# A bidirectional Mamba mixer: gate projection moved back, x product in chunks, one convolution chunk on TensorE

## The diff under test

`z` of the first gate chunk goes to the end of the prelude's list of products, and its Silu from the prelude to unit 1, behind the second direction's Silu. The x product waits for each Silu in turn and not for all three. The last chunk of the second direction's convolution is no longer made by ScalarE and VectorE: ScalarE copies the raw product to SBUF (`keep_raw`), GpSimd makes four diagonal matrices of taps, TensorE multiplies by them (`convolve`) between the dt products and `z`, and ScalarE adds the bias behind the exponential of dt (`keep_conv`). `raw` and `tap_diag` lie in buffers that are idle then. In the diff, the hunk that only declares four semaphores is left out.

```diff
--- before.py
+++ after.py
@@ -472,9 +472,11 @@
 
 
 Y_BANK, B_BANK, C_BANK, IN_BANK = (0, 6), 2, 3, 4
-PRELUDE = ([("u", d, c) for d in range(2) for c in range(CH)] + [("z", 0, 0), ("xd", 0, 0)] + [("dt", 0, c) for c in range(CH)])
+PRELUDE = ([("u", d, c) for d in range(2) for c in range(CH)] + [("xd", 0, 0)] + [("dt", 0, c) for c in range(CH)] + [("z", 0, 0)])
 
 READERS = {"u": "v", "z": "a", "xd": "v", "dt": "av"}
+BY_PE = ("u", 1, CH - 1)
+TAPS = 4
 
 LAZY = ([("z", 0, 1), ("z", 0, 2), ("xd", 1, 0)] + [("dt", 1, c) for c in range(CH)] + [("z", 1, c) for c in range(CH)])
 LAZY_BANK = 6
...
@@ -507,7 +509,7 @@
             return (job(*what) + 6) % 8
 
         def freed(j, engine):
-            return sum(engine in READERS[kind] for kind, _, _ in PRELUDE[:j + 1])
+            return sum(engine in READERS[what[0]] for what in PRELUDE[:j + 1] if what != BY_PE)
 
         def chunk(tile, c):
             return tile[:, c * T:(c + 1) * T]
@@ -586,8 +588,8 @@
                             at = (2 * d + part) * 2 * DI + col
                             last = nc.tensor.matmul(out, mem.in_wT[:, at:at + 128], mem.hT[:, part, :], start=part == 0, stop=part == 1)
                     elif kind == "xd":
-                        pe.wait_ge(silu_done, (d + 1) * CH)
                         for k in range(CH):
+                            pe.wait_ge(silu_done, d * CH + k + 1)
                             at = (d * CH + k) * XD
                             last = nc.tensor.matmul(out[0:XD], mem.xproj_wT[:, at:at + XD], chunk(mem.u[d], k), start=k == 0, stop=k == CH - 1)
                     else:
@@ -699,15 +701,28 @@
                     elif k < (1 + CH) * NBLK:
                         out_product(0, *divmod(k - NBLK, NBLK))
 
-                for j in range(len(PRELUDE)):
+                def convolve():
+
+                    pe.wait_ge(taps_made, TAPS)
+                    pe.wait_ge(raw_kept, 1)
+                    out, raw = images(bank(mem, job_bank(*BY_PE), T)), images(mem.raw)
+                    for k in range(TAPS):
+                        last = nc.tensor.matmul(out[:, :, 0:M - k], mem.tap_diag[:, k * 128:(k + 1) * 128], raw[:, :, k:M],
+                                                start=k == 0, stop=k == TAPS - 1, skip_group_check=True)
+                    last.then_inc(conv_made, 1)
+
+                for j in range(len(PRELUDE) - 1):
                     project(j)
+                convolve()
+                project(len(PRELUDE) - 1)
 
                 for c in range(2):
-                    pe.wait_ge(act_freed, freed(job("dt", 0, c), "a"))
-                    pe.wait_ge(ve_freed, freed(job("dt", 0, c), "v"))
+                    pe.wait_ge(act_freed, freed(job("dt", 0, c + 1), "a"))
+                    pe.wait_ge(ve_freed, freed(job("dt", 0, c + 1), "v"))
                     project_lazy(c)
 
                 spread_b(0)
+                pe.wait_ge(conv_kept, 1)
                 spread_c(0)
                 outputs = 0
                 for u in range(UNITS - 1):
@@ -761,7 +776,10 @@
                                          scale=mem.conv_w[:, (d * CH + c) * 4 + 3:(d * CH + c) * 4 + 4]).then_inc(conv_started, 1)
 
                 def silu_channel(d, c):
-                    act.wait_ge(conv_done, d * CH + c + 1)
+                    if ("u", d, c) == BY_PE:
+                        act.wait_ge(conv_kept, 1)
+                    else:
+                        act.wait_ge(conv_done, d * CH + c + 1)
                     nc.scalar.activation(chunk(mem.u[d], c), chunk(mem.u[d], c), ACT.Silu).then_inc(silu_done, 1)
 
                 def silu_gate(d, c):
@@ -771,6 +789,18 @@
                     else:
                         act.wait_ge(lazy_made, lazy("z", d, c) + 1)
                         nc.scalar.activation(chunk(mem.gate[d], c), lazy_bank("z", d, c), ACT.Silu).then_inc(lazy_freed, 1)
+
+                def keep_raw():
+
+                    act.wait_ge(made, job(*BY_PE) + 1)
+                    nc.scalar.activation(mem.raw, bank(mem, job_bank(*BY_PE), T), ACT.Copy).then_inc(raw_kept, 1)
+
+                def keep_conv():
+
+                    act.wait_ge(conv_made, 1)
+                    at = 2 * CH - 1
+                    nc.scalar.activation(chunk(mem.u[1], CH - 1), bank(mem, job_bank(*BY_PE), T), ACT.Identity,
+                                         bias=mem.conv_b[:, at:at + 1]).then_inc(conv_kept, 1)
 
                 def keep_z(c):
 
@@ -872,14 +902,14 @@
                 silu_channel(0, 0)
                 start_conv(1, 1)
                 silu_channel(0, 1)
+                keep_raw()
                 silu_channel(0, 2)
-                start_conv(1, 2)
-                silu_gate(0, 0)
                 act.preload_act_table(ACT.Exp)
                 keep_xd(0)
                 for c in range(CH):
                     size(c)
                 exp_sizes(0)
+                keep_conv()
                 act.preload_act_table(ACT.Ln)
                 log_sizes(0)
                 act.preload_act_table(ACT.Exp)
@@ -896,6 +926,7 @@
                         keep_c(2)
                         for c in range(CH):
                             silu_channel(1, c)
+                        silu_gate(0, 0)
                         silu_gate(0, 1)
                         silu_gate(0, 2)
                         act.preload_act_table(ACT.Exp)
@@ -956,6 +987,10 @@
                     nc.gpsimd.tensor_tensor(mem.split[d][low], mem.xd[d][low], mem.split[d][low], ALU.subtract).then_inc(split_ready, 1)
                     pool.wait_ge(split_ready, d + 1)
 
+                for k in range(TAPS):
+                    at = 2 * CH * TAPS - 1 - k
+                    nc.gpsimd.tensor_scalar(mem.tap_diag[:, k * 128:(k + 1) * 128], mem.ident, mem.conv_w[:, at:at + 1], None,
+                                            ALU.mult).then_inc(taps_made, 1)
                 for k in range(DECAYS):
                     nc.gpsimd.memset(images(mem.decay[k])[:, :, 0:1], 0.0).then_inc(zeroed, 1)
                 pool.wait_ge(zeroed, DECAYS)
@@ -1000,6 +1035,8 @@
 
                     tap_at = [0] * CH
                     for c, k in ((0, 1), (0, 2), (1, 1), (0, 3), (1, 2), (2, 1), (1, 3), (2, 2), (2, 3)):
+                        if ("u", d, c) == BY_PE:
+                            continue
                         if k == 1:
                             ve.wait_ge(conv_started, d * CH + c + 1)
                         else:
@@ -1637,6 +1674,7 @@
         for x, n in (("u", 2), ("decay", DECAYS), ("flow", FLOWS), ("dt", 2), ("dtu", 2), ("gate", 2), ("f_size", 2), ("c_row", C_ROWS), ("split", 2)):
             buffers[x] = [buffers[f"{x}{i}"] for i in range(n)]
         buffers["last_c"] = buffers["flow3"]
+        buffers["raw"], buffers["tap_diag"] = buffers["flow3"][:, 0:T], buffers["gate1"][:, 0:4 * 128]
         buffers["gated"] = buffers["gate"]
         mixer.close()
         late = stack.enter_context(nc.sbuf_tensor("late_slots", [128, LATE * PAIR_COLS], F32))[:]
```

More of the change, by code:

```diff
@@ L494, in mixer_stage @@
          b_made, row_made, row_kept, decayed, in_made, scanned, z_made, last_z_made, third_z_made, y_added, y_whole, zeroed, gate1_ready, gated, out_made,
-         ve_chain, rest_made) = semaphores(
+         ve_chain, rest_made, taps_made, raw_kept, conv_made, conv_kept) = semaphores(
             nc, stack, " ".join("m_" + x for x in (
@@ L499, in mixer_stage @@
                 "b_made row_made row_kept decayed in_made scanned z_made last_z third_z y_added y_whole zeroed gate1 gated out_made "
-                "ve_chain rest").split()))
+                "ve_chain rest taps raw_kept conv_made conv_kept").split()))
         UNITS = 2 * NS
```

## What the kernel has to compute

```python
xz = h @ in_w.T
u, z = jnp.split(xz, 2, axis=-1)
u_c = jnp.swapaxes(u, 1, 2)
u_c = jax.lax.conv_general_dilated(u_c, k, (1,), [(D_CONV - 1, 0)], feature_group_count=D_INNER)   # 4 taps
u = jax.nn.silu(jnp.swapaxes(u_c, 1, 2) + conv_b)
x_dbl = u @ xproj_w.T
dt, Bm, Cm = jnp.split(x_dbl, [DT_RANK, DT_RANK + D_STATE], axis=-1)
dt = jax.nn.softplus(dt @ dt_w.T + dt_b)
...
y = jnp.swapaxes(ys, 0, 1) + u * D
y = y * jax.nn.silu(z)
```

## Where the time went without the edit

| what | us |
|---|---|
| median of 3 runs (362.58 to 363.37) | 362.65 |
| the profiled execution: its time / its span | 362.12 / 358.9 (the slowest core of the page), 359.1 (core 3, of which the rows are) |
| VectorE's busy time over the span | 203.2 |
| VectorE's taps at 65.91 to 71.59, x11, busy | 5.68 |
| three x product matmuls (6 instructions) at 67.46, busy | 1.71 |
| four matmuls of `add_y` at 84.21 / at 87.31, busy | 3.02 / 1.61 |
| granted TensorE clock in 67 to 72 / 72 to 77 / 77 to 84 / 84 to 87 / 87 to 90 | 1.00 / 0.66 / 0.72 / 0.52 / 1.00 |
| VectorE's first `state_in` starts | 78.87 |
| loads into the late slots start, after the mixer | 185.51 |

### Its profile

One profiled execution on the slowest core, in us unless ns is written; L12 is line 12 of the kernel. 1 busy time (PEld: TensorE's weight loads), 2 busy tenths in 40 slices (PEclk: granted clock), 3 DMA queues, 4 the chain that ended last, 5 costly groups with the idle time before them and its releaser, 6 DMA issues. The chain is left out here.

```text
span 358.9 us, 6140 instructions; the slowest of 8 cores (355.8 to 359.1 us)
## 1 busy us (share of the span) xinstructions
PE 299.6 (83%) x2468; PEld 175.8 (49%) x2468; DVE 203.2 (57%) x320; ACT 121.9 (34%) x265; POOL 83.5 (23%) x70
## 2 busy tenths in 40 slices
PE   1799999966987967888789999999999949779983
PEld 1684478633433523444477354554544425646562
DVE  4999966899999999999956212211121111010113
ACT  1111153789998765866204300000100000000013
POOL 1000003025789986666621000000000000000000
PEclk9999999955999999999999999999999978998998
DMA  7999500899999070320209999999999999999970
GB/s 182 331 329 246 117 2 0 271 312 338 348 341 344 22 265 2 131 66 2 66 0 290 338 308 325 343 342 342 347 345 341 339 349 336 322 330 342 341 265 25
DMA packets 12324, 86.89 MB, mean 242 GB/s; under 512 B 1612, under 2 KB 2364, under 8 KB 3912
## 3 DMA queue, kind: packets, MB, share of 16 engines
q1 hardware_dynamic: 12140, 86.39, 73.5%
q10 hardware_dynamic: 156, 0.11, 0.1%
HBM read 86.27 MB, written 0.22 MB: 241 GB/s over the span
## 5 line engine op out<-in xcount | busy, mean ns | idle before, releaser
L946 POOL TENSOR_TENSOR flow<-flow,c_row 128x864 f32<-128x864 f32 x29 | 58.5, 2016 | 27.9 <-DVE flow L1073 26.5
L1073 DVE TENSOR_TENSOR_SCAN flow<-decay,psum 128x864 f32<-128x864 f32 x32 | 62.5, 1953 | 1.1
L647 PE MATMUL psum<-flow,ident 128*128 128x432 f32 x116 | 51.3, 566 | 8.3 <-POOL flow L946 7.9
L1517 ACT ACTIVATE mix_flat<-psum 128x192 f32<-128x192 f32 x16 | 5.3, 331 | 138.2 <-PE psum L1457 138.2
L1561 DVE TENSOR_TENSOR mix_flat<-psum,owner 128x288 f32<-128x288 f32 x16 | 7.3, 457 | 76.1 <-PE psum L1465 76.1
L856 ACT ACTIVATE decay<-first_late,a_neg 128x280 f32<-128x280 f32 x96 | 43.6, 522 | 12.5 <-DVE flow L1073 8.6
L647 PEld LDWEIGHTS psum<-flow,ident 128*128 128x128 f32 x116 | 21.0, 199 | 25.7 <-issue 13.4
L1543 DVE COPY rows<-psum 128x384 f32<-128x384 f32 x16 | 8.9, 558 | 39.7 <-PE psum L1162 36.9
L1162 PE MATMUL psum<-early_slots,xs_flat 128*16 128x384 f32 x252 | 31.4, 488 | 0.0
L1465 PE MATMUL psum<-mix_flat 128*72 128x192 f32 x128 | 24.7, 337 | 7.2 <-ACT mix_flat L1517 7.2
L1457 PE MATMUL psum<-early_slots,rows 128*32 128x192 f32 x504 | 27.4, 343 | 3.8 <-DMA early_slots<-in_experts 3.8
(11 more groups left out here) (227 smaller groups left out, 422.1 us busy)
## 6 DMA issues: line engine op xcount, KB each, us to landing
early_slots<-in_experts SPq DMA_DIRECT2D x42, 1152.0 KB, 29.4
late_slots<-in_experts SPq DMA_DIRECT2D x11, 1152.0 KB, 24.4
middle_slot<-in_experts SPq DMA_DIRECT2D x6, 1152.0 KB, 28.9
early_slots<-in_x_rest SPq DMA_DIRECT2D x3, 1512.0 KB, 18.6
w_slot<-in_experts SPq DMA_DIRECT2D x2, 1152.0 KB, 35.9
late_slots<-in_experts SPq DMA_DIRECT2D x2, 768.0 KB, 36.2
early_slots<-in_x_rest SPq DMA_DIRECT2D x2, 756.0 KB, 18.3
pack<-in_pack SPq DMA_DIRECT2D x1, 1201.5 KB
```

The lines of the kernel that those rows point to most:

```text
L647: last = nc.tensor.matmul(bank(mem, Y_BANK[d] + a, HALF), mem.ident, half(flow(u), a), start=n == 0, stop=n == NS - 1, skip_group_check=True)
L946: nc.gpsimd.tensor_tensor(chunks(flow(u)), chunks(flow(u)), mem.c_row[u % C_ROWS].unsqueeze(1).broadcast_to([128, CH, T]), ALU.mult).then_ ...
L1073: nc.vector.tensor_tensor_scan(tile[:, order], mem.decay[u % DECAYS][:, order], in_psum()[:, order], 0.0, ALU.mult, ALU.add).then_inc(scan ...
```

## Measured

The edit cost 0.67% of the run time.

The changed kernel takes 365.27 us (median of 6 runs, 364.57 to 366.77); before, 362.98 us over the 6 runs that it shared (362.58 to 363.37). The ratio is 1.0067, with a 95% interval of 1.0049 to 1.0085: 0.7% slower, some 2.3 us. In most executions of the last pair, and of the kernel before beside it, some cores had a mean clock of about 0.9 or less and took longer, so the times of that pair say little.

What follows compares the result with a forecast made beforehand. The prediction took VectorE to bound the mixer. It added -0.5 to +1 us from the prelude and +0.9 to +2.2 from unit 1, likeliest +1.6, to reach 364.2 us, range 362.2 to 365.8.

Steps and rivals of the forecast that it cites:

- Unit 1: In unit 1, add_y(0) waits for the gate's Silu, delaying state_in of unit 3: 0.9 to 2.2 us lost.
- the milder half of the range: In unit 1 at full clock, add_y(0) takes 1.61 us and only 0.9 us is lost.
- VectorE has no idle time later to take this back.: After unit 1, VectorE has no idle time to absorb the delay, so the 0.9 to 2.2 us loss stays.
- the way to the other side: TensorE keeps full clock through prelude and unit 1, winning 0.7 us or more; later slips absorb 0.9: 361.7 us; faster 0.17.
- The prelude: In the prelude, VectorE's add of the logarithm can start 0.5 us sooner; at low clock 0.5 to 1.5 us are lost.
- Both branches: In the prelude: at full clock four matmuls cost 2.2 us, 0.5 won; at low clock 3.71, 0.5 to 1.5 lost.
- The sum: Whole kernel: -0.5 to +1 us from the prelude, +0.9 to +2.2 from unit 1, likeliest +1.6: 364.2 us; slower 0.60.
- One for one to the end: What the prelude or a unit delays on VectorE delays the loads into freed slots and the end by the same amount.

Runs made afterwards that it cites:

- the last pair: Changed kernel with z copied out early plus seven transposes in TensorE's gap: 369.43 us, ratio 1.0042; beside it the changed kernel again: 366.32 us, ratio 1.0029.

## Looking back

### Why the prediction was right, and where its terms were off

The main cause of the slowdown is the first gate chunk's Silu in unit 1, the second of the 32 units. The product that it reads lies in a PSUM bank that `add_y(0)`, TensorE's sum of y for unit 0, writes over, and TensorE starts `add_y(0)` only when every product of the prelude is read. The last reader used to be done by 73.5 us; now it is this Silu, which ends at 86.3. Counted from the first `state_in` (VectorE's product of the input with a row of B, ahead of each scan), `add_y(0)` starts 2.8 us later. It runs for 3.25 us at the lower clock, and the row of B for unit 3 stands behind it: VectorE, which bounds the mixer, is idle for 2.4 to 2.5 us on every core. With `z` copied out early and nothing else altered, that idle time was gone and the ratio to the kernel before fell from 1.0067 to 1.0016; with the move alone in the old kernel the idle time was there and the ratio was 1.0038.

The second cause is the convolution on TensorE where the clock falls: it took 2.13 us on five cores and 3.0 to 4.1 us on three, and the logarithm of dt stands behind it. With seven transposes in TensorE's gap ahead of the dt products, it took 2.13 us on all eight cores and the ratio was 1.0018. By the slowest core the two mends thus look alike. The mean of the eight cores tells them apart (the mixer is counted from the first tap of the convolution to the statistics at its end, in one profile each; for the span, the median of the executions is given):

| kernel | mixer, mean of 8 cores, us | span, mean of 8 cores, us |
|---|---|---|
| before | 121.64 | 358.8 |
| changed | 123.38 | 360.9 |
| changed, `z` copied out early | 121.62 | 359.0 |
| before, `z` and its Silu moved alone | 123.66 | 361.0 |
| changed, logarithm ahead of the convolution's copy | 122.66 | 359.9 |
| changed, TensorE's gap filled | 122.85 | 360.3 |

The early copy gives back the whole 1.7 us that the cores lost in the mixer on average, the transposes 0.5. The changed kernel's span is from its first six executions, and it was 360.9 again when the kernel was run once more; the other spans are from one chip.

Step by step:

- **Unit 1.** Forecast: 2.2 us lost at the lower clock (0.9 at full clock), since `add_y(0)` waits for the Silu at about 87. Measured: 2.4 to 2.5 us on all cores, `add_y(0)` having taken 3.25 us and not 3.02. The mechanism was right, and `add_y(0)` took 3.25 us on all eight cores, so the milder half of the range did not occur.
- **"VectorE has no idle time later to take this back."** This step missed. The old kernel had 0.44 and 0.24 us of waits ahead of its seventh and eighth `state_in`; on six of eight cores TensorE caught up and these vanished, so the net loss there was 1.5 to 1.9 us (2.2 and 2.4 on the other two). I had read 1.1 us of idle time before the scans and overlooked that the `state_in` ahead of them had its own. It was priced only in the way to the other side. The two lines, from core 3 before the change:

```profile
97.77 1.06 DVE L1059 TENSOR_TENSOR psum<-first_late,psum 128x864 f32<-128x864 f32 x1 [0.44 <-PE psum L618]
...
101.06 1.06 DVE L1059 TENSOR_TENSOR psum<-first_late,psum 128x864 f32<-128x864 f32 x1 [0.24 <-PE psum L618]
```

- **The prelude.** Forecast: 0.5 us won, or 0.5 to 1.5 lost if the clock falls (the sum took 1 of it). Measured: 0.77 us won on the five cores at full clock, 0.1 to 1.6 lost on the other three. Both branches occurred and were somewhat too narrow. What failed is how they were put together: the forecast took one or the other for the kernel, while eight cores each draw one.
- **The sum.** The forecast's likeliest loss was 1.6 us, and the time rose by 2.3. In the mixer the eight cores lost 0.8 to 4.0 us, 1.7 on average: that this is so near 1.6 is in part luck, since unit 1 and the prelude were each off in both directions. The rest of the 2.3 us is the slowest core's share and what the cores take behind the mixer; how it divides between them stays open.
- **One for one to the end.** This held as far as the loads and not core by core beyond them. On core 3 the loads into the late slots start at 186.68 and not 185.51, later by 1.17, as is the mixer's end; on core 6 by 4.12. The spans of these two grew by 0.6 and 4.9 us. In the means of the table, mixer and span do move together, within 0.4 us.
- **Why 0.77 and not 0.5.** The forecast had the logarithm end at 76.1 us; on core 3 it ended at 75.81, as dt came a little earlier and the four matmuls took 2.13 us and not 2.2. VectorE then waited 0.61 us for it, so the one VectorE step that got shorter, as told below, gave nothing here. With the copy of the convolution behind the logarithm that wait was gone, and the gain on cores at full clock was 1.35 us (16.45 to 15.10).

The clock itself: on all cores TensorE had been idle for 0.98 us ahead of the dt products. Over 70 to 76 us three cores were then granted 0.61, 0.72 and 0.80 of full speed, the other five 1.00. In the kernel before the clock had fallen in that stretch too (0.66 on core 3 from 72 to 77), without harm, as no step that VectorE waited for stood behind it. The Trainium skill ("TensorE: Matmul & The Clock Gate", What's actually happening) says that the gate goes by how busy the engine has been recently, and that "the default state is throttled, and activity releases the throttle". The trace agrees: seven transposes in the gap kept the clock at 1.00 on all eight cores. The same program with the same gap kept full clock on some cores and lost it on others, so a single core's trace does not price such a gap.

### What to carry to other kernels

Before work is moved behind a later step because its result is needed late, look for who waits for its buffer: here not the gate's consumer but the next writer of its PSUM bank was on the path, and a copy of 0.4 us on an engine with slack frees it. Read idle time ahead of every instruction of the bounding engine, not only of the costliest one. Where a step moves onto TensorE beside a gap, price both clock levels and ask what the slowest of the cores will draw; matmuls to an idle bank in the gap (0.93 us of them here) can hold the clock. To tell two causes apart, compare the mean of the cores as well as the slowest.

### Not expected of the hardware

The fused step of VectorE that makes the rounding error of one plus the exponential (128x864, both inputs in SBUF) took 1.47 us before and 1.06 us after. GpSimd's subtraction beside it took 1.26 and 0.73 us. Before, on core 3, GpSimd's ran from 73.31 to 74.57 and VectorE's two steps from 73.38 to 75.48; after, GpSimd was done at 72.64, ahead of VectorE's at 73.14:

```profile
73.31 1.26 POOL L956 TENSOR_TENSOR split<-first_late,split 32x288 bf16<-32x288 f32 x1
73.38 0.60 DVE L1036 TENSOR_SCALAR flow<-flow 128x864 f32<-128x864 f32 x1
74.01 1.47 DVE L1038 SCALAR_TENSOR_TENSOR flow<-flow 128x864 f32<-128x864 f32 x1
```

```profile
71.91 0.73 POOL L987 TENSOR_TENSOR split<-first_late,split 32x288 bf16<-32x288 f32 x1
...
72.49 0.62 DVE L1073 TENSOR_SCALAR flow<-flow 128x864 f32<-128x864 f32 x1 [0.43 <-ACT flow L853]
73.14 1.06 DVE L1075 SCALAR_TENSOR_TENSOR flow<-flow 128x864 f32<-128x864 f32 x1
```

The first fence is the timeline before, the second after. With GpSimd's work out of its way the VectorE step was 0.41 us shorter, on all eight cores; the changed kernel gained nothing by it, since VectorE then waited 0.61 us for the logarithm. The Trainium skill ("SBUF — State Buffer", Who interferes with whom) says that a VectorE instruction with two SBUF inputs contends with a GpSimd instruction that reads SBUF; the trace agrees, with both instructions longer where they overlap. The step with one input (`TENSOR_SCALAR`) took 0.60 us beside GpSimd's and 0.62 apart from it. No run isolated it.
